# Two sets of rounded hidden rows in a graph network, and a longer pipeline over the experts' segments

### What is the reference?

```python
xn = _layernorm(x)
# graph network
combined = concatenate([xn, edge_attr_agg, u_expanded], axis=1)   # 256 + 64 + 128
h = relu(combined @ W1 + b1)                                       # 512
gnn = h @ W2 + b2                                                  # 256
x = x + gnn + mixer(xn)
# experts, on xf = _layernorm(x)
idx = argmax(xf @ router_w.T + router_b, axis=-1)
h = relu(einsum('nd,ndh->nh', xf, take(W1, idx)) + take(b1, idx))  # 64
x = x + relu(einsum('nh,nhd->nd', h, take(W2, idx)) + take(b2, idx))
```

### What does the change do?

- Graph network: `ghh` has two sets, used by turns (group g takes set g % 2). Rounding of group g waits for the down-product of g-2 and no longer of g-1. The second set lies where the raw weights were, so group 1 waits until these are used.
- Experts: first product two segments behind the transpose (before: one), second product two behind the first (before: one). `zsT` and `hsT` have three buffers in place of two; first products go to two banks by turns in place of three places in one bank; transposes take two banks in place of three; the idle product has a bank of its own. ScalarE copies the first weights of segment i-1 after normalising segment i (before: of segment i, ahead of it).
- Twelve buffers for loaded segments in place of nine.

```diff
-YIN = 9
+YIN = 12
-        ZS_BANK, O_BANK = [PT, PQ, PQT], [PH0, PH1, PY]
+        ZS_BANK, H_BANK, O_BANK = [PT, PQ], [PM, PS], [PH0, PH1, PY]
-        zsT = [sb(f"zsT{i}", [128, KC, P], F32, experts) for i in range(2)]
+        zsT = [sb(f"zsT{i}", [128, KC, P], F32, experts) for i in range(3)]
-        hsT = [sb(f"hsT{i}", [EH + 1, P], F32, experts) for i in range(2)]
+        hsT = [sb(f"hsT{i}", [EH + 1, P], F32, experts) for i in range(3)]
-        raw_place = sb("raw_place", [128, 4 * GH + 16])
+        odd_place = [both(f"ghh_odd{i}", [128, 2, GT]) for i in range(2)]
+        raw_end = sb("raw_end", [128, 64])
-        ghh = [both(f"ghh{i}", [128, 2, GT]) for i in range(2)]
+        ghh = [[both(f"ghh{i}", [128, 2, GT]) for i in range(2)], odd_place]
...
             def graph_hidden_high(g, c):
                 act.wait_ge(n_relu, 2 * g + c + 1)
-                if g:
-                    act.wait_ge(n_Y, 2 * (g - 1) + c + 1)
-                nc.scalar.copy(ghh[c][0][:, :, :], ghid[c][:, :, :]).then_inc(n_hhi, 1)
+                if g >= 2:
+                    act.wait_ge(n_Y, 2 * (g - 2) + c + 1)
+                elif g == 1:
+                    act.wait_ge(gw_lo, 2)
+                    act.wait_ge(gcol_pe, 1)
+                nc.scalar.copy(ghh[g % 2][c][0][:, :, :], ghid[c][:, :, :]).then_inc(n_hhi, 1)
...
-            for i in range(FSEGS + 2):
+            for i in range(FSEGS + 3):
                 if i < FSEGS:
-                    e = experts_of[i] = act.value_load(fkind_i[0:1, i:i + 1], min_val=0, max_val=EXP - 1)
-                    if i >= 3:
-                        act.wait_ge(f_h, i - 2)
-                    nc.scalar.copy(w1s[i % 3][:, :, :], fw1[:, :, bass.ds(e * EH, EH)]).then_inc(f_w1, 1)
                     act.wait_ge(F_IN[i % YIN], 16 * (i // YIN + 1))
...
+                if 0 <= i - 1 < FSEGS:
+                    n = i - 1
+                    e = experts_of[n] = act.value_load(fkind_i[0:1, n:n + 1], min_val=0, max_val=EXP - 1)
+                    if n >= 3:
+                        act.wait_ge(f_h, n - 2)
+                    nc.scalar.copy(w1s[n % 3][:, :, :], fw1[:, :, bass.ds(e * EH, EH)]).then_inc(f_w1, 1)
-                if i >= 2:
-                    n = i - 2
+                if i >= 3:
+                    n = i - 3
                     act.wait_ge(f_h, n + 1)
-                    if n >= 2:
-                        act.wait_ge(f_o, n - 1)
+                    if n >= 3:
+                        act.wait_ge(f_o, n - 2)
...
 # VectorE
-            for i in range(1, FSEGS + 3):
+            for i in range(1, FSEGS + 5):
...
-                    if n >= 2:
-                        dve.wait_ge(f_h, n - 1)
+                    if n >= 3:
+                        dve.wait_ge(f_h, n - 2)
-                if i >= 3:
-                    n = i - 3
+                if i >= 5:
+                    n = i - 5
...
 # TensorE
-                mm(PS[:, 256:256 + 128], ident[:, :], ones[:, :], True, True)
+                mm(PQT[:, 0:128], ident[:, :], ones[:, :], True, True)
-            for i in range(1, FSEGS + 3):
-                if i >= 3:
-                    n = i - 3
+            for i in range(1, FSEGS + 5):
+                if i >= 5:
+                    n = i - 5
...
-                if 0 <= i - 2 < FSEGS:
-                    n = i - 2
+                if 0 <= i - 3 < FSEGS:
+                    n = i - 3
...
-                    if n >= 3:
-                        pe.wait_ge(f_hTs, n - 2)
+                    if n >= 2:
+                        pe.wait_ge(f_hTs, n - 1)
...
-                    if n >= 3:
-                        pe.wait_ge(f_zT, n - 2)
+                    if n >= 2:
+                        pe.wait_ge(f_zT, n - 1)
```

More of the change, by code:

```diff
@@ L1060, in _ @@
                     route_input(i - 4)
-            act.wait_ge(f_bias, 2)
+            act.wait_ge(f_bias, 3)
             act.wait_ge(r_table, 2)
@@ L1076, in _ @@
                     ident_act(zs[i % 2][:, :], y[:, 0:D], scale=y[:, D:D + 1], bias=y[:, D + 1:D + 2]).then_inc(f_z, 1)
-                if i >= 2:
-                    n = i - 2
+                if 0 <= i - 1 < FSEGS:
[6 more added lines that the diff above has]
+                    n = i - 3
                     act.wait_ge(f_h, n + 1)
-                    if n >= 2:
-                        act.wait_ge(f_o, n - 1)
-                    nc.scalar.activation(hsT[n % 2][0:EH, :], PM[0:EH, (n % 3) * P:(n % 3 + 1) * P], ACT.Relu,
+                    if n >= 3:
+                        act.wait_ge(f_o, n - 2)
+                    nc.scalar.activation(hsT[n % 3][0:EH, :], H_BANK[n % 2][0:EH, 0:P], ACT.Relu,
                                          bias=fb1T[:, bass.ds(experts_of[n], 1)]).then_inc(f_hTs, 1)
@@ L1653, in graph_hidden_low @@
                 dve.wait_ge(n_hhi, 2 * g + c + 1)
-                nc.vector.tensor_tensor(ghh[c][1][:, :, :], ghid[c][:, :, :], f32(ghh[c][0][:, :, :]), ALU.subtract).then_inc(n_hlo, 1)
+                nc.vector.tensor_tensor(ghh[g % 2][c][1][:, :, :], ghid[c][:, :, :], f32(ghh[g % 2][c][0][:, :, :]), ALU.subtract).then_inc(n_hlo, 1)
             def graph_residual(g):
@@ L1771, in _ @@
             segment_tables(EXP, P, FSEGS, fkind, fkind_i, ffirst_i, 1, PS)
-            for i in range(2):
+            for i in range(3):
                 nc.vector.memset(hsT[i][EH:EH + 1, :], 1.0).then_inc(f_bias, 1)
-            for i in range(1, FSEGS + 3):
+            for i in range(1, FSEGS + 5):
                 if i - 1 < FSEGS:
@@ L1778, in _ @@
                     dve.wait_ge(f_T, n + 1)
-                    if n >= 2:
-                        dve.wait_ge(f_h, n - 1)
-                    nc.vector.tensor_copy(zsT[n % 2][:, :, :], chunks(ZS_BANK[n % 3], KC, P)).then_inc(f_zT, 1)
-                if i >= 3:
-                    n = i - 3
+                    if n >= 3:
+                        dve.wait_ge(f_h, n - 2)
+                    nc.vector.tensor_copy(zsT[n % 3][:, :, :], chunks(ZS_BANK[n % 2], KC, P)).then_inc(f_zT, 1)
+                if i >= 5:
+                    n = i - 5
                     y = yin[n % YIN]
@@ L2155, in graph_down @@
                     for j in range(PAIR):
-                        a = mm3(PY[0:P, j * D:(j + 1) * D], at(ghh[c], slice(None), m, slice(j * P, (j + 1) * P)),
+                        a = mm3(PY[0:P, j * D:(j + 1) * D], at(ghh[g % 2][c], slice(None), m, slice(j * P, (j + 1) * P)),
                                 at(g2, slice(None), 2 * c + m, slice(None)), c == 0 and m == 0 and j == 0, c == 1 and m == 1)
@@ L2210, in _ @@
             pe.wait_ge(f_w, 16 * (3 * (EXP // EXP_PART) + 1))
-            pe.wait_ge(f_bias, 2)
+            pe.wait_ge(f_bias, 3)
             pe.wait_ge(rw_ready, 2)
@@ L2228, in _ @@
                         pe.wait_ge(f_row, n - 2)
-                    mm(O_BANK[n % 3][0:P, 0:D], hsT[n % 2][:, :], fw2[:, bass.ds(experts_of[n] * D, D)], True, True).then_inc(f_o, 1)
-                if 0 <= i - 2 < FSEGS:
-                    n = i - 2
+                    mm(O_BANK[n % 3][0:P, 0:D], hsT[n % 3][:, :], fw2[:, bass.ds(experts_of[n] * D, D)], True, True).then_inc(f_o, 1)
+                if 0 <= i - 3 < FSEGS:
+                    n = i - 3
                     experts_of[n] = pe.value_load(fkind_i[0:1, n:n + 1], min_val=0, max_val=EXP - 1)
@@ L2234, in _ @@
                     pe.wait_ge(f_zT, n + 1)
-                    if n >= 3:
-                        pe.wait_ge(f_hTs, n - 2)
+                    if n >= 2:
+                        pe.wait_ge(f_hTs, n - 1)
                     for k in range(KC):
-                        a = mm(PM[0:EH, (n % 3) * P:(n % 3 + 1) * P], w1s[n % 3][:, k, :], zsT[n % 2][:, k, :], k == 0, k == KC - 1)
+                        a = mm(H_BANK[n % 2][0:EH, 0:P], w1s[n % 3][:, k, :], zsT[n % 3][:, k, :], k == 0, k == KC - 1)
                     a.then_inc(f_h, 1)
@@ L2242, in _ @@
                     pe.wait_ge(f_z, n + 1)
-                    if n >= 3:
-                        pe.wait_ge(f_zT, n - 2)
+                    if n >= 2:
+                        pe.wait_ge(f_zT, n - 1)
                     for k in range(KC):
-                        a = nc.tensor.transpose(ZS_BANK[n % 3][:, k * P:(k + 1) * P], zs[n % 2][:, k * 128:(k + 1) * 128], ident[0:P, 0:P])
+                        a = nc.tensor.transpose(ZS_BANK[n % 2][:, k * P:(k + 1) * P], zs[n % 2][:, k * 128:(k + 1) * 128], ident[0:P, 0:P])
                     a.then_inc(f_T, 1)
```

### Where does the old version spend its time?

How to read it: one execution, slowest core, us unless ns; L and a number is a source line. 1 busy time by engine, 2 the same in 40 slices (tenths; PEclk the granted TensorE clock), 3 DMA queues, 4 the chain that set the end, 5 groups by cost and what they waited for, 6 DMA issues and landing times.

```text
span 3191.5 us, 56112 instructions
## 1 busy us (share of the span) xinstructions
PE 2777.9 (87%) x18838; PEld 2532.0 (79%) x18838; DVE 2111.4 (66%) x4835; ACT 1523.6 (48%) x2947; POOL 1722.8 (54%) x1611
## 2 busy tenths in 40 slices
PE   4888899999889999979999997888889878881798
PEld 2667789999788999978899996888888878881555
DVE  8887567777656777665666776888888855552243
ACT  0434366666355666535565653444444444440344
POOL 0011187777678888867888861455445521115444
PEclk7998899999999999989999998999999988885778
DMA  3001223232233322223223321333323221102332
GB/s 115 26 26 30 76 60 67 58 67 58 63 88 67 67 66 64 63 67 84 65 60 68 67 46 58 106 83 84 86 83 88 68 52 42 27 11 62 83 83 72
DMA packets 255488, 207.87 MB, mean 65 GB/s; under 512 B 165433, under 2 KB 194314, under 8 KB 255205
## 3 DMA queue, kind: packets, MB, share of 16 engines
q1 hardware_dynamic: 197606, 162.55, 19.0%
q0 software_dynamic: 57600, 41.75, 6.8%
HBM read 136.93 MB, written 70.16 MB: 65 GB/s over the span
## 4 chain that ended last, share of the span: by engine, by line
PE 22%; POOL 13%; issue 9%; DVE 7%; ACT 3%; DVEq 1%; DMA 0%; ACTq 0%; POOLq 0%; SPq 0%
PE bank L373 19%; POOL edges_sorted L723 9%; POOL tokens_sorted L788 2%; DVE xh L1259 1%; PE bank L1801 1%; DVE hidh_lo L1295 1%; POOL r L701 1%; PE bank L2246 1%; DVE oh L1487 1%; POOL ehl L740 1%; ACT ghid L1015 1%; DVE bn L1250 1%; ACT hidh_hi L835 1%; ACT ehl L911 1%; DVE res L1284 0%
## 5 line engine op out<-in xcount | busy, mean ns | idle before, releaser
L723 POOL DMA_INDIRECT edges_sorted<-staging,pos_i x850 | 1061.4, 1249 | 253.7 <-issue 231.1
L829 ACT ACTIVATE hid<-bank,b1p 128x250 f32<-128x250 f32 x800 | 331.9, 466 | 388.2 <-PE bank L373 386.0
L373 PE MATMUL bank<-h_hi,w_hi 128*128 128x250 f32 x1600 | 482.6, 302 | 19.8 <-DVE h_lo L1279 19.7
L1295 DVE TENSOR_TENSOR hidh_lo<-hid,hidh_hi 128x500 fp32r<-128x500 f32 x400 | 296.5, 741 | 272.9 <-ACT hidh_hi L835 265.1
L373 PE MATMUL bank<-w_hi,hidh_hi 128*125 128x256 f32 x1600 | 468.6, 293 | 0.0
L373 PE MATMUL bank<-w_hi,hidh_lo 128*125 128x256 f32 x1600 | 451.1, 282 | 0.0
L373 PE MATMUL bank<-h_hi,w_lo 128*128 128x250 f32 x1600 | 451.1, 282 | 0.0
L373 PE MATMUL bank<-w_lo,hidh_hi 128*125 128x256 f32 x1600 | 450.0, 281 | 0.0
L373 PE MATMUL bank<-h_lo,w_hi 128*128 128x250 f32 x1600 | 448.0, 280 | 0.0
L373 PE MATMUL bank<-wqk,h 128*125 128x256 f32 x1600 | 379.8, 392 | 0.6 <-ACT mbc L880 0.6
L373 PEld LDWEIGHTS bank<-wqk,h 128*125 128x125 f32 x1600 | 305.5, 195 | 46.9 <-issue 1.2
(11 more groups left out here) (281 smaller groups left out, 5856.0 us busy)
## 6 DMA issues: line engine op xcount, KB each, us to landing
staging<-edges_sorted SPq DMA_DIRECT2D x103, 260.0 KB, 2.7
staging<-in_edge_attr SPq DMA_DIRECT2D x50, 531.2 KB
queries<-qn SPq DMA_DIRECT2D x100, 250.0 KB
qin<-queries SPq DMA_DIRECT2D x100, 250.0 KB
edges_sorted<-staging,pos_i POOLq DMA_INDIRECT x850
rows_in<-edges_sorted SPq DMA_DIRECT2D x50, 260.0 KB, 2.7
yin<-tokens_sorted SPq DMA_DIRECT2D x81, 127.0 KB
raw<-in_L_mix_W SPq DMA_DIRECT2D x8, 1024.0 KB, 6.1
```

The costliest lines, as they stand in the source:

```text
L373: return nc.tensor.matmul(o, left, right, start=start, stop=stop, skip_group_check=True)
L723: nc.gpsimd.indirect_dma_start(out=edges_sorted, out_offset=bass.IndirectOffsetOnAxis(ap=pos_i[:, i:i + 1], axis=0), in_=stage[:, slot, j, ...
L829: a = nc.scalar.activation(hid[c % 2][:, j, :], chunks(PH[c % 2])[:, j, :], ACT.Gelu, bias=b1p[:, 2 * c + j:2 * c + j + 1])
L1295: nc.vector.tensor_tensor(hidh[c % 2][1][:, :, :], hid[c % 2][:, :, :], f32(hidh[c % 2][0][:, :, :]), ALU.subtract).then_inc(f_lo, 1)
```

### What were the times without the change?

| | before |
|---|---|
| median of 3 runs | 3181.98 us (3181.03 to 3182.66) |
| the profiled execution | 3193.87 us, span 3191.5 us |
| mean granted clock of TensorE | 0.925 of full |
| busy: TensorE / VectorE / ScalarE / GpSimd | 87% / 66% / 48% / 54% |
| graph network, first and last group | about 2570 to 2870 us |
| experts' segments, first to last scatter | 2987 to 3187 us |

### Did it help?

The kernel now needs 3.4% less time.

The changed kernel takes 3072.61 us (3067.85 to 3077.36, 4 runs) where the kernel before takes 3182.03 us (3181.03 to 3182.66): the ratio is 0.9656, 95% interval 0.964 to 0.9673, or 109 us less.

The account below looks back on a forecast made before the run. VectorE was taken to bind the graph network at 9.5 us a group, saving 62 us; the experts' stage gave 10 less 2 us: 3182 - 62 - 8 = 3112 us, range 3085 to 3148.

Parts of the forecast that it names:

- The pause and its removal: Graph network: TensorE waits 2.0 us per group for the input's low part behind ScalarE's held rounding; two sets remove it.
- The clock: Graph network: granted clock averaged 0.83; without the stall mostly the high level, taking up to 2.0 us more per group.
- the period of 9.5 us: Graph network: VectorE binds at about 9 us; 9.5 us per group taken in place of 12.07, saving 62 us.
- 8.0 us for TensorE's work in a group: Graph network: 12.07 us falls to 10.1 without the wait, then to 8.0 us at the mostly high clock.
- The experts: 8 us forecast: Experts' stage: the longer pipeline saves 10 us, less 2 us for two more segments of drain.
- the right two sources: Experts' stage: some tenths from a segment near 2.1 us at 2.4 GHz, and hidden ScalarE stalls such as 1.21 us.
- The two segments of drain: Experts' stage: the longer pipeline costs 2 us for two more segments of drain.
- The floor: Experts' stage: GpSimd's scatters, one per segment, set a floor estimated close below 2 us.
- Twelve loads ahead: Experts' stage: loading twelve segments ahead brings nothing, since no wait on a load is seen after the first.
- The strongest way to the other side: Graph network: denser TensorE held at 1.2 GHz, a group 16 us, total about 3278 us; slower given 0.04.

### Why was the prediction wrong?

The main cause of the gain is the second set of rounded hidden rows in the graph network. With that part alone the kernel took 3090.5 us against 3188.4 us, 98 us less; the experts' part alone gave 18.5 us. The forecast of 3112 us was 39 us too high: some 28 us lie in the period taken for a group, 4 us in the drain of that stage, and 10 us in the experts' part (the terms add up to 42, which is 39 within the spread of the runs).

**The pause and its removal.** The prediction held that ScalarE, waiting for the only buffer of the rounded half, held up everything behind it, so that TensorE paused 2.0 us in each group for the low part of the next input. That was right: the waits of 49.8 us over 25 groups shrank to 4.5 us, both at the start.

**The clock.** It held that the low clock in this stage (0.83 to 0.85 on average) came from the pause, and would go with it. That was right, and shown by itself: with eight products of no use filling the pause and the wait left as it was, the clock rose to 0.99, a group took 10.47 us in place of 12.07, and the kernel 45 us less. Within the stage that is 24 x (12.07 - 10.47) = 38 us for the clock; the rest of the way, 24 x (10.47 - 8.35) = 51 us, is the pause itself. So more than two fifths of the 89 us that the buffer brought in this stage is the clock. The Trainium skill, page "TensorE: Matmul & The Clock Gate", section "What's actually happening", says that "the default state is throttled, and activity releases the throttle"; the trace agrees, and so does the sign of this run, in which useless activity saved time.

**The step that failed: the period of 9.5 us.** From the pause and the clock the prediction had worked out 8.0 us for TensorE's work in a group, and then set it aside: VectorE, 6.9 us busy, was to bind at about 9 us with its short dependent steps and its waits for GpSimd, and 9.5 us was taken. Measured were 8.32 us. The clock and VectorE's busy time were read from a window that ran 41 us past the input of the last group; from the first group's input to the last one's the clock was 0.85 and VectorE 153.6 / 24 = 6.4 us busy, and the same working gives 12.07 - 2.0 - 12.07 x 0.30 / 2 = 8.3 us, what was measured. TensorE was busy 197.1 of 199.7 us and the chain of waits through a group is TensorE alone; VectorE was busy 170.0 us, 7.1 us a group, and had the low part of the next input done half a microsecond before TensorE came to use it. From the timeline of the changed kernel (start us, us, engine, line, operation): done at 2674.58 + 0.42 = 2675.00, used at 2675.55.

```profile
2674.58 0.42 DVE L1657 TENSOR_TENSOR cT_hi<-bank,cT_hi 64x250 fp32r<-64x250 f32 x1
...
2675.55 0.29 PE L375 MATMUL bank<-cT_hi,g_hi 128*128 128x250 f32 x1
```

VectorE's little steps cost no time in the steady state: it stood idle for 29.7 of the 199.7 us, and TensorE waited for it only twice, at the start. That is 24 x (9.5 - 8.32) = 28 us, the larger share of the error. The 3.9 us in the drain of the stage had not been counted.

**The experts: 8 us forecast.** Alone this part measured 18.5 us. The sum named the right two sources, some tenths for a segment at the high clock and hidden stalls of ScalarE, and gave them 10 us where they brought more. A segment at the low clock still took 2.92 us, as the prediction held. At the high clock it came down from 2.1 us to as little as 1.60 us of unbroken TensorE work, five tenths; two first products of the kernel after, one segment apart (start us, us, engine line operation):

```profile
2977.13 0.64 PE L375 MATMUL bank<-zsT,w1s 128*64 128x125 f32 x4
...
2978.73 0.64 PE L375 MATMUL bank<-zsT,w1s 128*64 128x125 f32 x4
```

The rise of the clock from 0.79 to 0.84 between the output scatters can't be booked to the pipeline. The old pipeline took 199.5, 192.1 and 190.4 us there at clocks of 0.79, 0.85 and 0.87 in three traces, the new one 174.3, 171.6 and 167.1 us at 0.84, 0.86 and 0.87. At the same clock of 0.87 the new one is still 23 us shorter, so most of its gain is not the clock. The two segments of drain, forecast at 2 us, appear where the pipeline fills: from the last sorting scatter to the first output scatter 20.2 us in place of 16.4, and 18.0 and 18.1 us in the two other traces of the new pipeline with three row buffers.

**The floor.** The prediction set a floor close below 2 us for a segment by the scatters. There is none so high: the 50 sorting scatters went off every 76.2 / 49 = 1.56 us. The stage came to 2.18 us, and it was the landing of the output scatters that held it, not their issue. In the changed kernel a finished row buffer is free again only when its scatter has landed, median 4.3 us, and of the chain of waits over the stage 51.3% is this. In the kernel before VectorE had waited for a landing 6 times, 4.6 us. Who waited in the kernel after, and the time to landing:

```profile
DVE oidx L1798 <- DMA nodes_out<-orow,oidx: 67.4, 49, 3.6
```

```profile
DMA to landing us min/median/max: 3.3/4.3/6.6
```

Two stretches of the chain (start us, us, what):

```profile
2976.55 5.38 DMA nodes_out<-orow,oidx
2981.94 0.03 issue
2981.97 0.02 DVEq L1797
2981.99 0.04 issue
2982.03 0.10 DVE oidx L1798
2982.13 0.41 DVE orow L1800
...
2984.40 1.19 POOL nodes_out L800
2985.59 0.30 issue
2985.89 3.87 DMA nodes_out<-orow,oidx
```

With six row buffers in place of three (and nine loads ahead) a segment took 1.75 us, the clock was 0.96, and the kernel stood at 0.9526 of before in place of 0.9642, about 37 us, of which 27 us lie between the output scatters (140.0 in place of 167.1). How much of this is the clock and how much the waits was not separated, and six buffers in the old pipeline were not run. The Trainium skill, page "DMA: Bandwidth & Descriptors", section "Anatomy of one DMA — SWDGE (gpsimd) path", puts the larger part of a small transfer's fixed time into the completion after the data are written; its figure of about 2 us is under the 4.3 us that these scatters of 125 rows showed, and the measured value decides.

**Twelve loads ahead.** Forecast to bring nothing. Right: with nine the kernel kept its time (ratio 0.9642 against 0.9656), although ScalarE then waited 41.4 us for loads.

**The strongest way to the other side**, 3278 us, was that denser work would be held at 1.2 GHz. The granted clock of 0.99 in a stage with TensorE 99% busy rules it out here. The unbroken low-clock stretches of the experts' stage had suggested it, and there too the faster pace went with a higher clock: 0.96 where a segment took 1.75 us.

### What carries over to other kernels?

- Where an in-order engine waits for a buffer, look at what stands behind the wait in its queue, not at the instruction that waits. Here one rounding held up the next group's input, and a second buffer removed the pause in all groups but the first two.
- A pause of 2 us in 12 on TensorE was worth nearly twice its length, since the work after it ran at the low clock. Filling a pause with useless products shows in one run what the clock's share is, before any buffer is rebuilt.
- Once the pause goes, begin with TensorE's own work at the high clock as the period, read from the stage alone, and raise it only for another engine whose waits are seen to end last; here that gave 8.3, measured were 8.32, and the cautious 9.5 cost the forecast 28 us. And when a pipeline is lengthened, count the buffers at its far end against the landing time of its stores.

### What did the runs show of the hardware beyond that?

VectorE's small instruction for the shift (L1674 before, L1681 after: 125x2, two inputs in SBUF) took 0.156 us at the median before and 1.241 us after; in the new rhythm it falls beside GpSimd's addition of 125x512 numbers. The line in the kernel before, and then in the kernel after:

```profile
L1674 DVE SCALAR_TENSOR_TENSOR res<-gmv,res x25: 154/156/164, 2595.4 to 2879.9; 125x2 f32<-125x2 f32 x25
```

```profile
L1681 DVE SCALAR_TENSOR_TENSOR res<-gmv,res x25: 151/1241/1260, 2588.5 to 2785.3; 125x2 f32<-125x2 f32 x25
```

The timeline of the kernel after: the two start 0.27 us apart and end within 0.03 us, while one group earlier, where GpSimd's addition began only at 2664.06, the same instruction took 0.16 us.

```profile
2671.84 1.48 POOL L783 TENSOR_TENSOR res<-res,x_in 125x512 f32<-125x512 f32 x1
2672.11 1.24 DVE L1681 SCALAR_TENSOR_TENSOR res<-gmv,res 125x2 f32<-125x2 f32 x1
```

```profile
2663.61 0.16 DVE L1681 SCALAR_TENSOR_TENSOR res<-gmv,res 125x2 f32<-125x2 f32 x1
```

The Trainium skill, page "GPSIMD Engine Reference", section "1. Specifications", says that the two engines share their interfaces to SBUF and contend when a VectorE instruction has two inputs there; these rows agree, and no run here tested it alone. Another VectorE instruction with two inputs in SBUF, the difference of 128x500 numbers that began at 2671.51, ran 0.35 us into the same addition and took its usual 0.68 us; that one had begun before GpSimd's. 25 of them at 1.1 us more would be up to 27 us; VectorE's busy time in the graph network rose by 16.4 us, from 153.6 to 170.0, and that cost nothing, since VectorE had slack.
